# A two-layer graph transformer step on one core: statistics, one-hots, router and some orders rearranged

## The chip, the cores and the metric

The kernel runs on one core of one Trainium2 chip. The metric is device microseconds (us) of one execution; the median of the runs is given. Engines are named as in the profile: PE is TensorE, DVE VectorE, ACT ScalarE, POOL GpSimd, SP SyncE, which issues DMAs.

## The reference, cut to what matters

256 tokens (x is 256x512 fp32) with 4096 edges between them go through two layers. LN is layer norm over the 512 features.

```
layer 0: xn = LN(x)
  x += A @ (xn @ Wg) + b          A: 0/1 adjacency of the edges, both ways, + identity,
                                  scaled by deg**-0.5 of row and of column
     + linear_attention(xn) @ Wp + bp       8 heads of 64, feature map elu(t) + 1
  x += gqa(LN(x)), weights of 1 of 3 experts   chosen by a router:
                                  argmax(relu(mean over tokens @ w1 + b1) @ w2 + b2)
layer 1: xn = LN(x)
  x += relation_gnn(xn, exp(edge_weight - max)) + random_feature_attention(xn) @ Wo
  pooled = mean over tokens of x
  route = softmax(gelu(pooled @ w1 + b1) @ w2 + b2)    first 4: spatial expert, last 4: temporal
  sp = MHA(LN_s(x), weights[spatial]);  tm = LN_t(x) + causal MHA(LN_t(x), weights[temporal])
  x += cross_MHA(q from sp, k and v from tm)
  x += W2 gelu(W1 LN(x) + b1) + b2           512 -> 2048 -> 512
```

## The kernel before, in words

**Precision.** Most products of full precision are made of three fp32r products: each operand is split in a rounded high part and a low part, the difference. ScalarE rounds each quarter of a weight (128x512) to its high part (`round_quarter`, L1757). The low part is a subtraction, on GpSimd in `weight_low` (L2047), or on VectorE (L1228) for the quarters named in `LOW_ON_VECTOR`. Activations are split likewise; `turned_high` and `turned_low` do it for a transposed tile, `low_of` for whole chunks.

**Weights.** 34 weights of four quarters each stream from HBM in the order of `WEIGHTS` (mix_v, mix_k, mix_q, gnn, mix_p, ffn_q, ffn_k, ...; in layer 1's last part sp_q, sp_k, sp_v, tm_q, tm_k, ...) through a ring of raw slots (`wraw`), each free once its high and low parts are made. SyncE issues the transfers in this order (L482), with bias rows (L465) and columns between them. The split parts sit in four slots (`wh`, `wl`), free when the weight's last product is done. For ffn_q and sp_q, the quarters of every candidate expert are fetched before the route is known; all other routed weights are issued by SyncE only after it has read the route's index (`value_load` of `ridx`).

**Queues.** Each engine has its own instruction queue, written out by hand in one function per engine; order within an engine is the order of that text, and engines wait for each other on semaphores. PSUM has two accumulators and six banks that the jobs in `JOBS` take in turn. `keep_warm(n)` issues n products of the identity, two passes each, with no result that is used; they fill waits of TensorE (L550).

**Edge work.** Edges are taken in eight groups of 512. For each, one-hot matrices of sources and targets are made, on VectorE (`target_hots` L1194, `source_hots`, `plain_hots` L1217) and GpSimd (`source_hots`, L2062). Their products on TensorE count edges (`edge_group`, `late_counts`) and sum the gates (`edge_sums`). The plain groups in `PLAIN_ORDER` (6, 7, 5) carry counts only. The counts give the adjacency, its degree sum (L1511), the power of the degrees on GpSimd (L2104), and then the adjacency product (L984). GpSimd also adds two bias rows to X (L2098), between the last edge work and this power.

**Layer 0's attention.** Products of keys and values are copied by `diagonals` (L1274) into blocks from which the linear products are made (L793).

**Attentions.** ffn, sp, tm and cr are softmax attentions with heads in pairs: scores (L852), row maxima (L1356, L1359), exponents (L1816), transposed probabilities (L873, copied at L1370), values (L887). The inverted row sums of four heads are spread to 64 columns each by a broadcast copy (L1346), turned by TensorE (L900) and multiplied in; this happens twice in each attention. `spatial_low` (L1333) makes the low part of sp's output, from which cr_q is made (L578).

**Routers.** Both sum the tokens on TensorE, then make hidden layer, logits and an argmax on one partition (L1313 to L1324), which writes `ridx`. Each norm is `ln_stats` (L1180) and `ln_apply` (L1187) on VectorE, with the power of variance on GpSimd between them (L2037).

## Time and profile before

| | before |
|---|---|
| median of 3 runs | 341.87 us (341.69 to 342.08) |
| profiled execution | 341.91 us |
| its span | 340.1 us |
| PE busy | 321.3 us (94%) |
| PEld busy | 275.1 us (81%) |
| DVE busy | 231.3 us (68%) |
| ACT busy | 195.5 us (57%) |
| POOL busy | 196.6 us (58%) |
| moved by DMA | 45.93 MB, mean 135 GB/s |

The profile is of one execution. Its span goes from the first to the last recorded instruction, and the rest of the execution's time lies around it. Busy shares are averages over the whole span. The page also has the span in 40 slices, with the granted TensorE clock of each in tenths (39 of them show 9, that of 170 to 179 us shows 8), and the chain of waits that ended last.

### The profile page before, as it was taken

The page shows a single profiled execution, that of the slowest core. Times are in us where ns is not written, and L with a number is a line of the kernel's source. Part 1 is how long each engine was busy: PE and PEld are TensorE (multiplying, and loading weights), DVE is VectorE, ACT ScalarE, POOL GpSimd, SP SyncE. Part 2 cuts the span into 40 slices and gives each one's busy share as a digit, 9 for nine tenths or more (in the row PEclk, how much of TensorE's full clock was granted, in tenths as well). Part 3 has the DMA queues.
Part 4 walks back from the last instruction along what each step waited for, and adds up shares of the span by engine and source line. Part 5 has one row for each costly group of instructions (what it writes and reads, how often), then busy time and mean ns, then how long its engine had stood idle before and what let it go on. Part 6 is the DMA issues. An engine that isn't in the chain of part 4 may idle for free. (4 is left out here: it accounts for less than half of the span.)

```text
span 340.1 us, 6449 instructions
## 1 busy us (share of the span) xinstructions
PE 321.3 (94%) x2223; PEld 275.1 (81%) x2223; DVE 231.3 (68%) x422; ACT 195.5 (57%) x464; POOL 196.6 (58%) x172
## 2 busy tenths in 40 slices
PE   7999989999989999999989799999999989999996
PEld 7789767699766899977888579878799857899884
DVE  4999997649696613586587786165528888999700
ACT  3898959446993433342467893466726783475300
POOL 4888740145991582600246997384676981679900
PEclk9999999999999999999989999999999999999999
DMA  7970570039994071000038998043133551000000
GB/s 230 350 295 1 129 251 1 2 116 291 387 336 142 29 182 44 27 2 0 0 113 264 364 392 305 25 144 135 71 135 113 196 170 64 31 3 1 2 31 31
DMA packets 25842, 45.93 MB, mean 135 GB/s; under 512 B 3794, under 2 KB 3794, under 8 KB 25810
## 3 DMA queue, kind: packets, MB, share of 16 engines
q1 hardware_dynamic: 25522, 45.47, 40.2%
q8 instruction: 18, 0.29, 0.4%
q14 instruction: 14, 0.11, 0.1%
q10 hardware_dynamic: 288, 0.05, 0.1%
HBM read 44.99 MB, written 0.52 MB: 134 GB/s over the span
## 5 line engine op out<-in xcount | busy, mean ns | idle before, releaser
L2047 POOL TENSOR_TENSOR wl<-wraw,wh 128x512 fp32r<-128x512 f32 x123 | 166.3, 1352 | 59.5 <-ACT wh L1757 48.3
L1757 ACT CAST wh<-wraw 128x512 fp32r<-128x512 f32 (+1 forms) x136 | 77.6, 623 | 20.6 <-PE bank L569 6.9
L578 PE MATMUL bank<-XT,wh 128*128 128x256 f32 x208 | 51.5, 286 | 1.4 <-issue 0.6
L578 PE MATMUL bank<-XT,wl 128*128 128x256 f32 x208 | 50.9, 283 | 0.0
L578 PEld LDWEIGHTS bank<-XT,wh 128*128 128x128 f32 x208 | 39.8, 191 | 2.8 <-issue 1.4
L578 PEld LDWEIGHTS bank<-XT,wl 128*128 128x128 f32 x208 | 39.8, 191 | 0.0
L2037 POOL TENSOR_TENSOR rstd<-ve,half 128x1 f32<-128x1 f32 x14 | 8.2, 589 | 46.9 <-DVE ve L1182 43.0
L1816 ACT ACTIVATE PR<-bank,nmax 128x256 f32<-128x256 f32 (+1 forms) x64 | 28.9, 468 | 6.0 <-DVE nmax L1356 3.1
L585 PE MATMUL bank<-XT,wh 128*128 128x256 f32 x208 | 28.7, 283 | 0.0
L585 PEld LDWEIGHTS bank<-XT,wh 128*128 128x128 f32 x208 | 26.6, 192 | 0.0
L565 PE MATMUL bank<-wh,XT 128*128 128x512 f32 x56 | 22.8, 408 | 1.5 <-POOL wl L2047 1.5
L1370 DVE COPY PT<-bank 128x512 f32<-128x512 f32 (+1 forms) x32 | 19.7, 646 | 5.0 <-PE bank L873 5.0
L565 PE MATMUL bank<-wl,XT 128*128 128x512 f32 x56 | 22.0, 393 | 0.0
L550 PE MATMUL bank<-ident 128*128 128x128 f32 x114 | 17.7, 313 | 1.7 <-POOL half L2067 1.7
L1228 DVE TENSOR_TENSOR wl<-wraw,wh 128x512 fp32r<-128x512 f32 x13 | 15.1, 1200 | 5.9 <-ACT wh L1757 5.9
L550 PEld LDWEIGHTS bank<-ident 128*128 128x128 f32 x114 | 16.6, 227 | 1.9 <-POOL half L2067 1.7
L1359 DVE TENSOR_REDUCE nmax<-bank 128x2 f32<-128x512 f32 x24 | 15.1, 682 | 3.1 <-PE bank L852 3.1
L887 PE MATMUL bank<-PT,V 128*64 128x256 f32 (+1 forms) x128 | 16.5, 378 | 0.1
L873 PE MATMUL bank<-ident,PR 128*128 128x128 f32 x120 | 16.3, 276 | 0.0
L569 PE MATMUL bank<-wh,XT 128*128 128x512 f32 x56 | 15.2, 392 | 0.0
L873 PEld LDWEIGHTS bank<-ident,PR 128*128 128x128 f32 x120 | 13.3, 141 | 1.6 <-ACT PR L1816 0.2
L565 PEld LDWEIGHTS bank<-wh,XT 128*128 128x128 f32 x56 | 10.5, 188 | 5.0 <-POOL wl L2047 2.8
(314 smaller groups left out, 717.4 us busy)
## 6 DMA issues: line engine op xcount, KB each, us to landing
wraw<-in_weights SPq DMA_DIRECT2D x88, 256.0 KB, 5.9
wraw<-in_sp_w SPq DMA_DIRECT2D x28, 256.0 KB, 4.6
wraw<-in_ffn_w SPq DMA_DIRECT2D x24, 256.0 KB, 6.6
wraw<-in_tm_w SPq DMA_DIRECT2D x16, 256.0 KB, 7.1
rslot<-in_rows SPq DMA_DIRECT2D x9, 256.0 KB, 6.4
X<-in_x SPq DMA_DIRECT2D x2, 256.0 KB, 3.2
router_w<-in_routers SPq DMA_DIRECT2D x1, 512.0 KB
out<-ZN SPq DMA_DIRECT2D x2, 256.0 KB, 2.0
```

The lines of the kernel that those rows point to most:

```text
L550: mm(ps[:, 0:P], ident[:, :], ident[:, :], start=True, stop=True)
L565: mm(ps[:, :], src[0][:, c, token(t)], part, start=begin and c == i == 0, stop=False)
L569: last = mm(ps[:, :], src[1][:, c, token(t)], parts(quarter(w, c))[0], start=False, stop=c == DC - 1)
L578: mm(ps[:, f * N:(f + 1) * N], part[:, token(2 * (j % 2) + f)], src[0][:, c, :], start=begin, stop=False, skip_group_check=True)
L585: last = mm(ps[:, f * N:(f + 1) * N], parts(quarter(w, c))[0][:, token(2 * (j % 2) + f)], src[1][:, c, :], start=False, stop=c == DC - 1, ...
L873: last = transpose(ps[:, token(i)], PR[:, h % 4, q * N + k * P:q * N + (k + 1) * P], ident[:, :])
L887: last = mm(acc[p // 2][s, at + skip:at + N], V[:, t, p, s], PT[:, h % 4, t * N:(t + 1) * N - skip], start=at == t == 0, stop=at > 0 and t ...
L1228: v.tensor_tensor(lo, raw(k), hi.bitcast(F32), ALU.subtract).then_inc(low_done[1], 1)
L1370: v.tensor_copy(PT[:, h % 4, 0:w], bank(f"{name}.t{h}")[:, 0:w]).then_inc(read_of(f"{name}.t{h}"), 1)
L1757: s.copy(parts(k)[0], raw(k, choice)).then_inc(high_done, 1)
L1816: last = s.activation(PR[:, h % 4, t * N:t * N + keys], bank(f"{name}.s{h}")[:, t * N:t * N + keys], ACT.Exp, bias=nmax[:, h, t:t + 1], ac ...
L2047: g.tensor_tensor(lo, raw(k, choice), hi.bitcast(F32), ALU.subtract).then_inc(low_done[0], 1)
```

## The change

`LOW_ON_VECTOR` gets three more quarters: the third of mix_k and the fourth of ffn_q and of sp_q. `rstd` gets two more columns, so that the powers of two norms don't share cells; three semaphores are new. SyncE reads the temporal index ahead of sp_v's transfers instead of sp_k's.

```diff
-LOW_ON_VECTOR = [4 * WEIGHTS.index(w) + c for w, cs in (("mix_v", (1, 3)), ("mix_k", (3,)), ("mix_q", (1, 3)), ("ffn_k", range(DC)),
+LOW_ON_VECTOR = [4 * WEIGHTS.index(w) + c for w, cs in (("mix_v", (1, 3)), ("mix_k", (2, 3)), ("mix_q", (1, 3)), ("ffn_q", (3,)), ("ffn_k", range(DC)),
+                                                        ("sp_q", (3,)),
...
-        rstd = sb("rstd", [P, NT])
+        rstd = sb("rstd", [P, 2 * NT])
...
-                if w == "sp_k":
-                    index["tm"] = nc.sync.value_load(ridx[0:1, 3:4], min_val=0, max_val=K1 - 1)
...
+                    index["tm"] = nc.sync.value_load(ridx[0:1, 3:4], min_val=0, max_val=K1 - 1)
```

TensorE: more padding ahead of the gate's transpose and less behind it; mix_v's first products wait for one token tile at a time; the counts are split; products of edge group 7 go between the steps of the first router. The second router's sums over tokens are taken of X times the inverted deviation, with one product of ones and the scaled negative mean behind them, instead of the normalised tile; its padding and order differ. up_0 can start on one chunk of the features.

```diff
-                for c in range(DC + LAG):
+                for t in range(NT):
+                    high_out(pe, f"xT0.{t}")
+                    for c in range(LAG):
+                        pe.wait_ge(high_done, quarter(w, c) + 1)
+                        mm(pss[t][:, :], src[0][:, c, token(t)], parts(quarter(w, c))[0], start=c == 0, stop=False)
+                for c in range(LAG, DC + LAG):
...
-                            mm(pss[t][:, :], src[0][:, c, token(t)], parts(quarter(w, c))[0], start=c == 0, stop=False)
-                    if c < LAG:
-                        continue
+                            mm(pss[t][:, :], src[0][:, c, token(t)], parts(quarter(w, c))[0], start=False, stop=False)
...
-            def fresh_features(w, jobs, src, high, low):
+            def fresh_features(w, jobs, src, high, low, first=None):
...
+                    if first and i == 0:
+                        first()
+                        for j in range(2):
+                            features_with_high(pss[j], w, src, j, (0,), True)
+                        high(0)
+                        for j in range(2):
+                            features_with_high(pss[j], w, src, j, (1,), False)
+                        continue
...
-            def late_counts():
...
-                ps = take("cnt.late")
-                for g in PLAIN_ORDER:
+            def late_counts(ps, gs):
...
+                for g in gs:
...
-                last.then_inc(full_of("cnt.late"), 1)
...
-            def edge_sums(g, cs):
+                if g == PLAIN_ORDER[-1]:
+                    last.then_inc(full_of("cnt.late"), 1)
...
+            def edge_sums(g, cs, ts=range(NT)):
...
-                    for t in range(NT):
+                    for t in ts:
...
-                            if name in ("sp", "cr"):
-                                pe.wait_ge(q_low, 2 * (name == "cr") + h // 4 + 1)
+                            if name == "cr":
+                                pe.wait_ge(q_low, h // 4 + 1)
...
-            keep_warm(8)
+            keep_warm(13)
...
-            keep_warm(9)
+            keep_warm(2)
...
-            for t in range(NT):
-                high_out(pe, f"xT0.{t}")
...
-            late_counts()
+            counts = take("cnt.late")
+            late_counts(counts, PLAIN_ORDER[:-1])
...
+            late_counts(counts, PLAIN_ORDER[-1:])
...
-            to_features("xT1", XN, LN_FFN)
-            edge_sums(7, range(1))
+            turn_tile("xT1", XN, LN_FFN, 0)
+            edge_sums(7, range(1), range(1))
+            turn_tile("xT1", XN, LN_FFN, 1)
+            edge_sums(7, range(1), range(1, NT))
+            edge_sums(7, range(1, 2))
...
+            edge_sums(7, range(2, 3), range(1))
...
-            edge_sums(7, range(1, EG))
+            edge_sums(7, range(2, 3), range(1, NT))
+            edge_sums(7, range(3, EG))
...
-            keep_warm(8)
...
-            for t in range(NT):
-                pe.wait_ge(ln_out, 2 * LN_X3 + t + 1)
...
+            def pool_tokens(t):
...
+                stored(pe, f"per_o.{t}")
+                pe.wait_ge(mean_scaled, t + 1)
...
-                    last = mm(sums[:, c:c + 1], XN[:, t, token(c)], V[:, 0, 0, P:P + 1], start=t == c == 0,
-                              stop=t == NT - 1, skip_group_check=True)
-                if t == 0:
-                    keep_warm(2)
-            last.then_inc(full_of("r1.sum"), 1)
+                    mm(sums[:, c:c + 1], X[:, t, token(c)], rstd[:, t:t + 1], start=t == c == 0, stop=False,
+                       skip_group_check=True)
+                return mm(sums[:, 0:DC], V[:, 0, 0, P:P + 1].broadcast_to([P, P]),
+                          pool_t[:, t, 0:1].broadcast_to([P, DC]), start=False, stop=t == NT - 1, skip_group_check=True)
...
+            pool_tokens(0)
+            keep_warm(4)
+            pool_tokens(1).then_inc(full_of("r1.sum"), 1)
+            keep_warm(2)
+            router_hidden(1)
+            pe.wait_ge(ln_out, 2 * LN_X3 + NT)
...
-            router_hidden(1)
+            router_logits(1)
...
-            router_logits(1)
...
-                           lambda i: stored(pe, f"xT4.{i}"))
+                           lambda i: stored(pe, f"xT4.{i}"), lambda: pe.wait_ge(first_chunk, 1))
```

VectorE: the statistics of the first norm come first, the two normalised tiles stand around the gate's maxima, and the low parts of xT0 ahead of the gate's exponent; mix_k's low parts come ahead of the second group's target hots; plain hots move behind the diagonals, the last group behind `linear_out`. The spread (L1346) is a maximum over an axis of one element instead of a copy. `spatial_low` takes its half j, one half ahead of tm's last head and one behind its probabilities. The second router's norm reads X as copied by ScalarE. sp's weights for keys are scaled when they are rounded, so its queries go unscaled from the bank to their high and low parts.

```diff
-            def weight_low(w):
+            def weight_low(w, choice=None):
...
-                        v.tensor_tensor(lo, raw(k), hi.bitcast(F32), ALU.subtract).then_inc(low_done[1], 1)
+                        if w == "sp_k":
+                            v.scalar_tensor_tensor(lo, raw(k, choice), SCALE, hi.bitcast(F32), ALU.mult, ALU.subtract)\
+                                .then_inc(low_done[1], 1)
+                        else:
+                            v.tensor_tensor(lo, raw(k, choice), hi.bitcast(F32), ALU.subtract).then_inc(low_done[1], 1)
...
-            def spatial_low():
...
-                for j in range(2):
...
+            def spatial_low(j):
...
+                job = f"sp_o.{j}"
+                dve.wait_ge(split_high, 5 + j)
+                for f in range(2):
...
-                    v.tensor_copy(spread(j).rearrange("p t (h n) -> p t h n", n=64),
-                                  rprob[:, :, hs].unsqueeze(3).broadcast_to([P, NT, 4, 64])).then_inc(sums_inverted, 1)
+                    v.tensor_reduce(spread(j).rearrange("p t (h n) -> p t h n", n=64),
+                                    rprob[:, :, hs].unsqueeze(3).broadcast_to([P, NT, 4, 64]).unsqueeze(4), AX.X, ALU.max)\
+                        .then_inc(sums_inverted, 1)
...
+            for t in range(NT):
+                dve.wait_ge(x_loaded[t], 16)
+                ln_stats(LN_IN0, t, X)
...
-            dve.wait_ge(dst_ready, 1)
-            for t in range(NT):
-                dve.wait_ge(x_loaded[t], 16)
-                ln_stats(LN_IN0, t, X)
+            ln_apply(LN_IN0, 0, X, XN)
...
-            for t in range(NT):
-                ln_apply(LN_IN0, t, X, XN)
+            ln_apply(LN_IN0, 1, X, XN)
+            for t in range(NT):
+                turned_low("xT0", XT, t)
...
-            for t in range(NT):
-                turned_low("xT0", XT, t)
...
+            dve.wait_ge(dst_ready, 1)
...
+            weight_low("mix_k")
...
-            weight_low("mix_k")
...
-            plain_hots(6)
...
-            for g in PLAIN_ORDER[1:]:
+            for g in PLAIN_ORDER[:-1]:
...
+            plain_hots(PLAIN_ORDER[-1])
...
+            dve.wait_ge(route_ready, 1)
+            weight_low("ffn_q", v.value_load(ridx[0:1, 0:1], min_val=0, max_val=K0 - 1))
...
-            for t in range(NT):
-                filled(dve, f"per_o.{t}")
-                ln_stats(LN_X3, t, bank(f"per_o.{t}")[:, :].unsqueeze(1).broadcast_to([P, NT, D]))
+            def sums_of(t):
+                return bank(f"per_o.{t}")[:, :].unsqueeze(1).broadcast_to([P, NT, D])
...
+            def pooled_mean(t):
...
+                dve.wait_ge(ln_rstd, 2 * LN_X3 + t + 1)
+                v.scalar_tensor_tensor(pool_t[:, t, 0:1], mv[:, t, 0:1], -1.0, rstd[:, t:t + 1], ALU.mult, ALU.mult)\
+                    .then_inc(mean_scaled, 1)
...
-            for t in range(NT):
-                ln_apply(LN_X3, t, bank(f"per_o.{t}")[:, :].unsqueeze(1).broadcast_to([P, NT, D]), XN)
-                normed_variance(t)
+            filled(dve, "per_o.0")
+            ln_stats(LN_X3, 0, sums_of(0))
+            pooled_mean(0)
+            stored(dve, "per_o.0")
+            ln_apply(LN_X3, 0, X, XN)
+            filled(dve, "per_o.1")
+            ln_stats(LN_X3, 1, sums_of(1))
+            normed_variance(0)
+            pooled_mean(1)
+            stored(dve, "per_o.1")
+            ln_apply(LN_X3, 1, X, XN)
+            normed_variance(1)
...
-                v.tensor_scalar(ZN[:, t, :], XN[:, t, :], rstd[:, t:t + 1], None, ALU.mult).then_inc(ln_out, 1)
+                v.tensor_scalar(ZN[:, t, :], XN[:, t, :], rstd[:, NT + t:NT + t + 1], None, ALU.mult).then_inc(ln_out, 1)
...
+            dve.wait_ge(route_ready, 2)
+            weight_low("sp_q", v.value_load(ridx[0:1, 2:3], min_val=0, max_val=K1 - 1))
...
-            for j in range(2):
-                scaled_query(f"sp_q.{j}", j, lambda c: scol[:, c:c + 1])
-            for j in range(2):
-                query_low("sp", j)
+            v.tensor_scalar(scol[:, DC:2 * DC], scol[:, DC:2 * DC], SCALE, None, ALU.mult).then_inc(key_bias, 1)
+            dve.wait_ge(key_bias, 1)
+            for j in range(2):
+                job = f"sp_q.{j}"
+                dve.wait_ge(q_high, 2 * SPLIT_SCORES.index("sp") + j + 1)
+                for f in range(2):
+                    c = 2 * j + f
+                    last = v.scalar_tensor_tensor(QR[1][:, c, :], bank(job)[:, f * N:(f + 1) * N], scol[:, c:c + 1],
+                                                  QR[0][:, c, :].bitcast(F32), ALU.add, ALU.subtract)
+                last.then_inc(read_of(job), 1)
...
-            attention("tm", lambda: value_row(1, "tm_v"), behind_probs=spatial_low)
+            attention("tm", lambda: value_row(1, "tm_v"), lambda: spatial_low(0), lambda: spatial_low(1))
```

ScalarE: two rounded quarters of mix_v and the first tile of xT0 go ahead of the gate's exponent. Rounding is an activation with a scale. A Gelu whose result isn't used stands ahead of the router. X is copied from the bank once the statistics are there.

```diff
-                s.copy(parts(k)[0], raw(k, choice)).then_inc(high_done, 1)
+                scale = SCALE if WEIGHTS[i] == "sp_k" else 1.0
+                s.activation(parts(k)[0], raw(k, choice), ACT.Copy, scale=scale).then_inc(high_done, 1)
...
-            def shifted(job, dst, bias, j, scale=1.0):
+            def shifted(job, dst, bias, j, scale=1.0, first=None):
...
+                    if f and first:
+                        last.then_inc(first, 1)
...
-            def query_high(name):
+            def query_high(name, bias=None):
...
+                    if bias:
+                        filled(act, f"{name}_q.{j}")
+                        shifted(f"{name}_q.{j}", QR[0], bias, j).then_inc(q_high, 1)
+                        continue
...
+            for c in range(2):
+                round_quarter(quarter("mix_v", c))
+            turned_high("xT0", XT, [0])
...
-            for c in range(2):
-                round_quarter(quarter("mix_v", c))
-            turned_high("xT0", XT)
+            turned_high("xT0", XT, [1])
...
-            for t in range(NT):
-                act.wait_ge(ln_out, 2 * LN_X3 + t + 1)
+            act.wait_ge(params_loaded, 16 * 7)
+            s.activation(hid_c[:, :], column("r1_b1"), ACT.Gelu)
+            for t in range(NT):
+                act.wait_ge(ln_var, 2 * LN_X3 + t + 1)
...
-            query_high("sp")
+            act.wait_ge(scol_loaded, 16)
+            query_high("sp", lambda c: scol[:, c:c + 1])
...
-            act.wait_ge(scol_loaded, 16)
+            act.wait_ge(key_bias, 1)
...
-                shifted(f"xT4.{j}", XT[0], lambda c: column("nm_b", c), j, lambda c: column("nm_w", c))\
+                shifted(f"xT4.{j}", XT[0], lambda c: column("nm_b", c), j, lambda c: column("nm_w", c),
+                        None if j else first_chunk)\
```

GpSimd: the first norm's powers go ahead of the source hots. mix_p's low parts go ahead of the adds to X, which now wait for all the plain hots.

```diff
+                    at = NT * (n == LN_Z) + t
...
-                    g.tensor_tensor(rstd[:, t:t + 1], ve[:, t:t + 1], half[:, 0:1], ALU.pow).then_inc(ln_rstd, 1)
+                    g.tensor_tensor(rstd[:, at:at + 1], ve[:, t:t + 1], half[:, 0:1], ALU.pow).then_inc(ln_rstd, 1)
...
+            rsqrt(LN_IN0)
...
-            rsqrt(LN_IN0)
...
+            weight_low("mix_p")
+            pool.wait_ge(hots_plain, len(PLAIN_ORDER))
...
-            pool.wait_ge(hots_plain, 1)
-            weight_low("mix_p")
```

## Rows read from the trace of the kernel before

**Rows 1.** Windows view: each engine's busy us (x count), granted clock, DMA share, GB/s.

```profile
162.90:173.90 11.00, 9.78 (x71) 9.05 (x70) 7.97 (x26) 7.10 (x14) 1.73 (x3) 0.84 0.00 0
```

**Rows 2.** Timeline, 0 to 17 us: start, duration, operation [idle before, releaser].

```profile
0.75 0.89 SPq L449 DMA_DIRECT2D X<-in_x  x2
...
4.50 0.69 DVE L1180 BATCH_NORM_STATS2 bn<-X 128x6 f32<-128x512 f32 x1
...
6.90 1.16 DVE L1187 TENSOR_SCALAR XN<-X,mv,rstd 128x512 f32<-128x512 f32 x2
...
9.76 1.63 PE L624 MATMUL bank<-wh,XT 128*128 128x512 f32 x6
...
16.95 0.50 PE L565 MATMUL bank<-wh,XT 128*128 128x512 f32 x1 [0.58 <-POOL wl L2047]
```

**Rows 3.** The page's DMA issues: KB each, median us from issue to landing.

```profile
X<-in_x SPq DMA_DIRECT2D x2, 256.0 KB, 3.2
```

**Rows 4.** Timeline, 33 to 58 us.

```profile
33.40 6.05 POOL L2098 TENSOR_TENSOR X<-X,rslot 128x512 f32<-128x512 f32 x4
...
38.35 2.56 DVE L1217 TENSOR_SCALAR PR<-iota,edge_f 128x256 bf16<-128x256 bf16 x8
...
43.91 2.03 PE L793 MATMUL bank<-KV,Q 128*128 128x130 f32 x16 [1.71 <-DVE KV L1274]
...
57.92 0.70 PE L984 MATMUL bank<-ZN,XN 128*128 128x512 f32 x1
```

**Rows 5.** Timeline, first router to ffn_k.

```profile
79.49 0.62 ACT L1757 CAST wh<-wraw 128x512 fp32r<-128x512 f32 x1 [2.43 <-DMA wraw<-in_ffn_w]
...
80.89 0.39 PE L578 MATMUL bank<-XT,wh 128*128 128x256 f32 x1 [0.37 <-DVE wl L1228]
```

**Rows 6.** Instructions of the spread: duration ns min/median/max, first and last start.

```profile
L1346 DVE COPY big<-rprob x8: 426/964/1407, 99.5 to 277.4; 128x512 f32<-128x512 f32 x8
```

**Rows 7.** Timeline, ffn's reductions and spread, sp_o's corrections.

```profile
81.53 0.69 DVE L1547 TENSOR_REDUCE rowsum<-att 128x2 f32<-128x512 f32 x1
...
101.00 0.66 PE L900 MATMUL bank<-ident,big 128*128 128x128 f32 x4 [0.87 <-DVE big L1346]
...
102.97 0.75 DVE L1346 COPY big<-rprob 128x512 f32<-128x512 f32 x1
...
241.63 1.65 DVE L1333 SCALAR_TENSOR_TENSOR XT<-bank,scol,XT 128x256 fp32r<-128x256 f32 x4
...
243.38 0.36 PE L578 MATMUL bank<-XT,wh 128*128 128x256 f32 x1 [0.62 <-issue]
```

**Rows 8.** Timeline, second router to the spatial scores.

```profile
162.91 1.95 PE L550 MATMUL bank<-ident 128*128 128x128 f32 x16
...
169.23 1.28 ACT L1961 ACT_TABLE_LOAD   x1
...
169.54 3.36 PE L550 MATMUL bank<-ident 128*128 128x128 f32 x16
...
169.91 0.97 DVE L1419 TENSOR_SCALAR K<-bank,col 128x256 f32<-128x256 f32 x2
...
170.53 0.30 ACT L1961 ACTIVATE r<-r 1x8 f32<-1x8 f32 x1
...
172.14 0.16 DVE L1324 TENSOR_SCALAR ridx<-r 1x2 int32<-1x2 f32 x1
...
173.66 2.48 SPq L482 DMA_DIRECT2D wraw<-in_sp_w  x4
...
187.78 2.59 ACT L1757 CAST wh<-wraw 128x512 fp32r<-128x512 f32 x4 [1.47 <-DMA wraw<-in_tm_w]
...
192.07 1.10 PE L852 MATMUL bank<-KR,QR 64*128 64x256 f32 x14 [1.67 <-DVE KR L1410]
```

**Rows 9.** Timeline, up_0.

```profile
289.98 0.83 PE L550 MATMUL bank<-ident 128*128 128x128 f32 x6
...
291.24 0.36 PE L578 MATMUL bank<-XT,wh 128*128 128x256 f32 x1 [0.42 <-ACT XT L1837]
```

18 lines of the change are left out of this document (8 added, 10 removed).

## Prediction

> **What bounds the kernel now.** I read the page first: TensorE is busy for 321.3 of 340.1 us and the last chain runs on it alone from 291 us on. So the question is where TensorE waits and what work could fill the wait. The table of stretches then shows where it isn't dense: the stage of the second router, 162.9 to 173.9 us, where the granted clock also averages 0.84 [rows 1]. Last I went along TensorE's timeline and took each start that comes late, with its releaser. Eight places carry the case:
> - the start: the first real product of mix_v begins at 9.76, after statistics that start at 4.50 behind the edge work and a normalised tile at 6.90 [rows 2]. X itself is there sooner: issued at 0.75 [rows 2], 3.2 us to landing [rows 3].
> - mix_k: TensorE waits at 16.95 for the third quarter's low part from GpSimd [rows 2].
> - the linear attention: it waits 1.71 us before 43.91 for the diagonal blocks. VectorE made eight plain one-hots (2.56 us) just ahead of them [rows 4].
> - the first router: TensorE waits at 80.89 for a quarter of ffn_k that ScalarE could only round at 79.49, having waited 2.43 us for its transfer [rows 5].
> - the spread of the inverted sums: 0.87 us of wait at 101.00; the copy ahead of it takes 426 to 1407 ns, eight times in the kernel [rows 6, 7].
> - cr_q: late at 243.38, behind four corrections of sp_o that end at 243.28 [rows 7].
> - the second router and the stage behind it: TensorE starts spatial scores at 192.07 after 1.67 us of wait [rows 8].
> - up_0: late at 291.24 [rows 9].
>
> **The change, part by part.** The profiled execution is 341.91 us, its span 340.1, so 1.8 lie around the span; the median of the runs is 341.87, and I reckon against 341.91.
>
> *Start.* X lands at about 3.95 (0.75 + 3.2), so the first statistics can start about 0.6 sooner than 4.50 [rows 2, 3]. The first normalised tile follows at about 6.1 instead of 6.90, and ScalarE takes the tile before the exponent. The keep-warm products move from behind the gate's transpose to ahead of it: 13 and 2 instead of 8 and 9, so their sum falls by two, and they end by then. Mix_v starts at about 8.85: -0.9. ScalarE's third and fourth rounded quarters bound this from below. The edge reduction and the cast that were first now fit behind statistics; nothing waits for them before 6.3.
> *mix_k.* The third low part goes to VectorE, which makes it as soon as its own rounding is done. TensorE has this quarter at about 15.35 instead of 16.95, then waits up to 0.5 for the fourth, whose transfer isn't moved. Net lead behind mix_k: 1.15. VectorE pays one more subtraction and puts the second group's target hots behind both; that is hidden, since in before it stood in GpSimd's way at that point.
> *Diagonals.* VectorE arrives at about the same time as before and no longer has 2.56 us of plain hots in front; the copies run from 39.6 and end near 41.1. TensorE is there at 40.9. Linear products start at 41.2 instead of 43.91: -2.7 [rows 4]. The moved hots are then made while GpSimd is idle, since mix_p's low parts have gone ahead of the adds to X: I count 1.6 for eight, an estimate below the 2.56 that eight took beside GpSimd's adds [rows 4].
> *The adds to X.* Here part of that is given back. The four adds (6.05 for four, 1.5 each) now wait for the last plain hots, at about 48.2, and end between 53.7 and 54.2. VectorE's add of the identity reads SBUF twice beside them, and GpSimd's power of the degrees is queued behind them. The degree sum comes at 53.9 to 54.4; the adjacency product starts at about 56.1 instead of 57.92 [rows 4]. **Term one: -1.8.** Bounds: -1.0 (adds and VectorE block each other throughout), -2.6 (they don't, and TensorE keeps its lead). I take the value that the chain through the degrees gives, nearer the lower bound's side than TensorE's own.
> *First router.* Edge products now stand in three waits of TensorE, so it gains about 1.0 there; ffn_q's last low part on VectorE takes another 0.3 off. But the ffn_k transfer is issued only after the route, which doesn't move against the adjacency product. The wait at 80.89 grows by what was gained [rows 5]. **Term two: 0**, bounds 0 and -1.0.
> *Spread by a reduction over one element.* No row shows such a reduction with 512 results. Rows from both sides: a reduction of 512 elements from SBUF takes 0.69 while GpSimd works [rows 7], and the copy it replaces takes 0.43 at best, 1.41 at worst [rows 6]. I take 0.69, as it is the same amount read on the same engine. Six of the eight are exposed. In ffn: 1.41 and 0.75 become 0.69, -0.78 [rows 6, 7]. In cr, two copies either side of the median 0.96: -0.55 [rows 6]. In the second halves of sp and tm the copy runs at the minimum 0.43, so it costs +0.26 each, of which 0.1 is slack: +0.42. **Term three: -0.9**, bounds -2.0 (0.5 each) and +1.0 (1.0 each).
> The Trainium skill speaks against this edit: its page "VectorE: DVE Perf Modes", section on the perf-mode tiers, has fp32 copies from SBUF at twice the rate of a reduction, which has one rate only. The 0.43 against 0.69 in the rows agree with it; by that rule alone, without the copies that were held up, all six would lose 0.26 each and the term would be +1.5.
> *Corrections of sp_o.* Two of the four (1.65 us in all) move ahead of the last head copies, where VectorE was idle for 5 us. Cr_q needs both banks; TensorE's own values end near 243.0, so of 0.8 it gets **-0.55** (term four; the reduction's share is in term three). Bounds -0.3, -0.8 [rows 7].
> *Second router.* Statistics are followed at once by the scaled mean; TensorE sums X itself, at about 165.2 for the second tile, and the hidden layer starts at 166.75, some 1.0 sooner. The eight keep-warm products ahead of it (16 passes, 1.95 us at 162.91) are replaced by useful ones and four. The Gelu table is loaded earlier. The Exp table (1.28 us at 169.23) then loads at about 168.15 and the exponent could run at 169.45, but VectorE's shift of xT3.1 (0.97 us at 169.91) now starts at 169.1 and ends at 170.1, so the reciprocal comes at 170.1 instead of 170.95: the route is 0.85 earlier [rows 8].
> The Trainium skill, page "ScalarE: Activation LUTs", section on what ACT_TABLE_LOAD costs, counts a drain of 1380 ns on top of a load of 1283. Here the exponent starts at 170.53, 0.02 behind the load, so the trace doesn't bear the drain out. By the page the exponent would wait until 170.8 and the route would gain 0.1.
> SyncE issued the first sp_k transfer at 173.66, 1.36 after the route at 172.30, with two indices read one after the other [rows 8]. One is moved behind sp_v, about 0.55 saved: that transfer is 1.4 earlier. The queries' rounding comes straight from the bank, without the two 1.7 us subtractions that GpSimd held up. What then ends last is again the transfer of tm_q, on which ScalarE waits at 187.78 before it can round the keys [rows 8]. It moves with sp_k's, as more than 3 us of transfers are in flight. **Term five: -1.4** at 192.07, bounds -0.8 (the moved index read delays tm_q by 0.55) and -1.7. The last low part of sp_q on VectorE saves TensorE 0.9 at 180, which the same wait takes back. The added key bias scaling and ScalarE's scaled rounding (same 0.62 each) lie in that wait too.
> *up_0.* It can start after the first of two activations, but not before the keep-warm products are through. Their last end is at 290.81, and back-to-back products overlap a little, so I count 290.65 instead of 291.24: **-0.6** (term six), bounds -0.4 and -0.7 [rows 9].
>
> Sum: -1.8 + 0 - 0.9 - 0.55 - 1.4 - 0.6 = -5.25; 341.91 - 5.25 = 336.66, so 336.6.
>
> **Rivals.**
> *The clock falls at a worse moment.* In before 16 keep-warm passes took 3.36 us at 169.54, against 1.95 for 16 at 162.91: 0.21 and 0.11 to 0.12 each, the levels 1.2 and 2.4 GHz [rows 8]. It fell after a stretch of single-column products and idle bits, and it fell on padding. If it falls 2 us sooner, the eight passes of the hidden layer, the transposes and the logits (18 passes) cost 0.1 more each, 1.8 in all: term five is gone and the time is 338.0 to 338.4. For it: more single-column products there now, and less padding. Against: less idle time.
> *TensorE keeps what it gains.* The adds to X don't hold the degrees and the ffn_k transfer isn't what binds: 0.8 and 1.0 more, 334.8. Against: ScalarE's 2.43 us wait [rows 5].
> *The router terms come to nothing.* Terms one and five are given back to transfers; three, four and six stay: 339.9. Against: the 1.71 us wait at 43.91 is plainly behind VectorE's queue [rows 4].
> *Slower: the one-element reduction closes a group per element.* At c us each the six exposed ones change the time by 6c - 5.04 (5.04 is the six copies with the slack: 1.41 + 0.75 + 1.93 + 0.86 + 0.1). The other terms are -4.35. It is slower by 0.7 from c = 1.68 on; at 2.0 the time is 344.5. For it: no row has more than four results. Against: the reduction with two results costs 0.69, inside the range of the copies of as many elements [rows 6, 7].
>
> **Chances and range.** 0.2% of the time is 0.7 us, about what a measurement of this kernel can tell from none. Forecast 0.50, clock 0.25, keeps its gains 0.12, router terms lost 0.06, slow reduction 0.04, and 0.03 for something that I don't see. All but the last two are faster: 0.92; same 0.03, slower 0.05. Range 334.8 to 339.4: from the better rival to the worse ones, with the late end for terms at their poorer bounds together.
>
> **What would show it.** Statistics near 3.9; mix_v near 8.85; linear products near 41.2 with no long wait; the adjacency product near 56.1, behind the degree power; a longer wait at ffn_k's last quarter; reductions of 0.69 in the spread beside GpSimd; route 0.85 sooner than the first term shifts it, first sp_k transfer 0.8 behind it; spatial scores about 3.9 sooner than 192.07 in all (terms one, three's -0.78 and five). The forecast is wrong if the half-clock stretch covers the hidden layer, if the reductions take over 1 us, or if the adds to X end after 55.

## The result, and the profile after

The changed kernel's median was 339.77 us (338.59 to 341.03, 5 runs) against 341.69 (341.04 to 342.08, 5 runs) for the kernel before: ratio 0.9936, 95% interval 0.9911 to 0.9961. Faster, but by 1.9 us where 5.25 were forecast, and outside the range by 0.4. The changed kernel scatters more than the kernel before. Run twice more it gave 338.69 and 338.01; over all its 17 runs the median is 338.78 (336.10 to 341.03), and over 63 runs of the kernel before 342.28 (341.04 to 345.00). So the gain is about 3.5 us. The median of all 17 lies inside the forecast's range and that of the first five outside it, so that much is luck of the draw; but 3.5 us is still 1.7 less than was forecast. The forecast itself, 336.6, lies near the lower end of the single runs. Three runs are more than 1.5% above the fastest of their kernel and are left out of the ratios below (two of e1, its profiled one among them, and one of e5); without them the two medians would be 338.98 and 337.04.

The page of the changed kernel, its first profiled execution (340.40 us, span 338.6):

```profile
span 338.6 us, 6447 instructions
PE 322.4 (95%) x2215; PEld 275.3 (81%) x2215; DVE 228.6 (68%) x426; ACT 196.6 (58%) x467; POOL 191.5 (57%) x169
```

TensorE is as busy as before in a shorter span. I followed the same starts on TensorE as in the prediction. Times are starts in us; "third" is the third execution profiled of the unedited changed kernel (337.01 us, span 335.22). The forecast's column is worked out from its terms.

| start of | before | after, first | after, third | forecast |
|---|---|---|---|---|
| mix_v | 9.76 | 10.04 | 8.62 | 8.85 |
| linear products | 43.91 | 44.44 | 41.49 | 41.2 |
| adjacency product | 57.92 | 59.49 | 56.56 | 56.1 |
| ffn's scores | 88.70 | 89.92 | 86.81 | 86.9 |
| transposes xT2, behind ffn | 112.92 | 113.31 | 110.23 | 110.3 |
| spatial scores | 192.07 | 191.72 | 188.36 | 188.1 |
| cr_q | 243.38 | 242.86 | 239.48 | 239.3 |
| up_0 | 291.24 | 289.74 | 286.36 | 286.0 |
| end of span | 340.08 | 338.60 | 335.22 | 334.8 |

The third execution follows the forecast to within 0.5 us all the way. The first is 3 us behind the third at the linear products, and still so at the end; what was forecast for the later stages it mostly gets. The same program did both. What differs is what TensorE did in its first 8 us. Timeline of the first execution, TensorE (start, duration, operation, [idle before]):

```profile
1.69 5.91 PE L551 MATMUL bank<-ident 128*128 128x128 f32 x26 [1.69 <-POOL half L2132]
7.40 0.42 PE L944 MATMUL bank<-ident,gmax 128*128 128x128 f32 x1
```

and VectorE in the same execution:

```profile
3.83 0.69 DVE L1204 BATCH_NORM_STATS2 bn<-X 128x6 f32<-128x512 f32 x1 [3.83 <-DMA X<-in_x]
7.86 0.29 DVE L1465 TENSOR_REDUCE gmax<-bank 128x1 f32<-128x128 f32 x1 [1.27 <-PE bank L944]
8.26 0.54 DVE L1211 TENSOR_SCALAR XN<-X,mv,rstd 128x512 f32<-128x512 f32 x1
11.08 1.17 DVE L1473 TENSOR_TENSOR ewr<-ew,ewr 128x32 fp32r<-128x32 f32 x1
12.29 3.52 DVE L1256 TENSOR_TENSOR wl<-wraw,wh 128x512 fp32r<-128x512 f32 x2
```

The statistics start at 3.83, as forecast against 4.50 [rows 2]. But the 26 padding passes take 5.91 us, about 0.22 us each, which is the pace of the half clock (the prediction has 0.21 against 0.11 to 0.12). The trace's record of the granted clock begins, at full speed, only at 7.76; in the kernel before it was 5.06. The windows view shows 1.00 for the stretch ahead of that moment, since nothing is on record there, so the pace of the passes is the check: four passes from 7.61 on take 0.69. The gate's transpose stands behind them, VectorE waits 1.27 us for it, and its second normalised tile, which e5 below makes at 6.66, comes at 8.26. Its two low parts of mix_v then take 3.52 us together. The same two rows in the second execution profiled of the unedited kernel, where the clock rose at 5.42:

```profile
9.97 1.17 DVE L1473 TENSOR_TENSOR ewr<-ew,ewr 128x32 fp32r<-128x32 f32 x1
11.17 1.29 DVE L1256 TENSOR_TENSOR wl<-wraw,wh 128x512 fp32r<-128x512 f32 x2
```

GpSimd's row of the first execution over the same stretch:

```profile
10.91 4.36 POOL L2112 TENSOR_TENSOR wl<-wraw,wh 128x512 fp32r<-128x512 f32 x3 [0.70 <-ACT wh L1810]
```

and its rows of the second:

```profile
9.79 1.29 POOL L2112 TENSOR_TENSOR wl<-wraw,wh 128x512 fp32r<-128x512 f32 x1 [0.48 <-ACT wh L1810]
12.31 3.05 POOL L2112 TENSOR_TENSOR wl<-wraw,wh 128x512 fp32r<-128x512 f32 x2 [1.23 <-ACT wh L1810]
```

With the early rise VectorE's two subtractions fall into GpSimd's pause from 11.08 to 12.31 and take 1.29 together. With the late one they stand beside the second and third of GpSimd's three, which begin at 12.29 and 13.65, and take 3.52. VectorE's queue has hardly a pause from there up to the diagonals (1.1 us of idle time in all from 8 us on, in both executions), so no pause takes the delay back. Two later rows, first execution and then second:

```profile
21.14 1.17 DVE L1485 TENSOR_TENSOR ew<-ew 128x32 f32<-128x32 f32 x1
31.45 1.50 DVE L1291 SCALAR_TENSOR_TENSOR K<-PR,PT 128x512 f32<-128x512 f32 x2
```

```profile
18.80 0.19 DVE L1485 TENSOR_TENSOR ew<-ew 128x32 f32<-128x32 f32 x1
28.51 1.50 DVE L1291 SCALAR_TENSOR_TENSOR K<-PR,PT 128x512 f32<-128x512 f32 x2
```

The lag between the two queues is 1.12 us ahead of mix_v's low parts and 3.36 behind them. Mix_k's low parts then take 1.44 against 2.39 and bring it to 2.40, the small subtraction above puts 0.98 on it, the rows between take 0.44 off, and from the row at 31.45 on it is 2.94. So VectorE arrives 3 us late:

```profile
44.44 0.80 PE L805 MATMUL bank<-KV,Q 128*128 128x130 f32 x5 [0.72 <-DVE KV L1302]
59.49 0.70 PE L996 MATMUL bank<-ZN,XN 128*128 128x512 f32 x1 [0.81 <-DVE XN L1542]
```

against, in the second execution,

```profile
41.50 2.03 PE L805 MATMUL bank<-KV,Q 128*128 128x130 f32 x16 [0.41 <-DVE KV L1302]
56.55 3.70 PE L996 MATMUL bank<-ZN,XN 128*128 128x512 f32 x8 [0.83 <-DVE XN L1542]
```

A delay of 1.1 us at mix_v (10.04 against 8.93) has become 2.9 at the linear products, and stays. The Trainium skill, page "SBUF — State Buffer", section on who interferes with whom, says that a VectorE instruction with two SBUF inputs contends with a GpSimd instruction that reads SBUF; these rows agree with it, 1.29 against 3.52 us for the same two instructions.

### The profile page after: what moved, and what is told of

It reads as the page before. It is cut to its first block and busy times, and to the rows that moved or that the text cites. A ratio compares the mean times of both kernels' runs of the same rounds, so it can differ in the third digit from the quotient of the medians.

```text
span 338.6 us, 6447 instructions
## 1 busy us (share of the span) xinstructions
PE 322.4 (95%) x2215; PEld 275.3 (81%) x2215; DVE 228.6 (68%) x426; ACT 196.6 (58%) x467; POOL 191.5 (57%) x169
## 5 line engine op out<-in xcount | busy, mean ns | idle before, releaser
L2112 POOL TENSOR_TENSOR wl<-wraw,wh 128x512 fp32r<-128x512 f32 x120 | 161.2, 1343 | 64.1 <-ACT wh L1810 54.3
L1810 ACT ACTIVATE wh<-wraw 128x512 fp32r<-128x512 f32 (+1 forms) x136 | 78.4, 629 | 21.4 <-PE bank L570 6.9
L551 PE MATMUL bank<-ident 128*128 128x128 f32 x102 | 17.0, 326 | 1.7 <-POOL half L2132 1.7
L1256 DVE TENSOR_TENSOR wl<-wraw,wh 128x512 fp32r<-128x512 f32 x12 | 12.5, 1082 | 3.3 <-ACT wh L1810 3.3
```

The lines of the kernel that those rows point to most:

```text
L551: mm(ps[:, 0:P], ident[:, :], ident[:, :], start=True, stop=True)
L1810: s.activation(parts(k)[0], raw(k, choice), ACT.Copy, scale=scale).then_inc(high_done, 1)
L2112: g.tensor_tensor(lo, raw(k, choice), hi.bitcast(F32), ALU.subtract).then_inc(low_done[0], 1)
```

## The experiments

All ratios are to the kernel before on the same chip. The total of one kernel varies by 1.6 to 5.8 us from run to run, so I read each edit first from its place in the trace, and only then from the median. "Rise" is the moment at which the clock's record of the profiled execution begins at full speed. "Late" below means a rise after 7 us.

| run | median (range), runs | ratio (95%) | rise | mix_v | linear products | adjacency product |
|---|---|---|---|---|---|---|
| changed, first | 339.77 (338.59 to 341.03), 5 | 0.9936 (0.9911 to 0.9961) | 7.76 | 10.04 | 44.44 | 59.49 |
| e7, changed again | 338.69 (336.10 to 339.01), 6 | 0.9880 (0.9849 to 0.9910) | 5.42 | 8.93 | 41.50 | 56.55 |
| e15, changed, third | 338.01 (336.64 to 339.80), 6 | 0.9865 (0.9821 to 0.9908) | 4.70 | 8.62 | 41.49 | 56.56 |
| e8, before again | 342.85, 1 | | 7.74 | 10.78 | 44.89 | 58.93 |
| e1, padding | 340.26 (336.64 to 342.08), 8 | 0.9915 (0.9879 to 0.9952) | 10.28 | 12.17 | 46.58 | 61.66 |
| e2, start | 338.69 (337.49 to 340.42), 6 | 0.9906 (0.9879 to 0.9933) | 5.49 | 9.71 | 42.55 | 57.77 |
| e3, middle | 341.11 (338.20 to 342.94), 12 | 0.9972 (0.9946 to 0.9998) | 4.63 | 8.62 | 43.44 | 57.59 |
| e4, copy | 339.05 (337.95 to 339.57), 6 | 0.9910 (0.9890 to 0.9930) | 5.91 | 9.16 | 41.48 | 56.54 |
| e5, untied | 338.12 (336.39 to 342.21), 6 | 0.9889 (0.9852 to 0.9927) | 6.20 | 8.85 | 41.91 | 56.97 |
| e6, route | 337.10 (335.58 to 337.69), 6 | 0.9839 (0.9811 to 0.9867) | 6.27 | 9.33 | 42.42 | 57.32 |
| e9, three edits | 336.64 (335.61 to 338.98), 6 | 0.9825 (0.9792 to 0.9857) | 6.22 | 8.86 | 42.13 | 57.18 |
| e14, three edits again | 337.37 (335.75 to 338.28), 6 | 0.9835 (0.9792 to 0.9878) | 7.64 | 9.54 | 41.71 | 56.77 |
| e10, mix_k | 338.53 (336.95 to 340.64), 6 | 0.9878 (0.9846 to 0.9911) | 7.30 | 9.82 | 42.81 | 58.22 |
| e12, index | 337.22 (336.54 to 341.45), 6 | 0.9874 (0.9830 to 0.9918) | 4.58 | 8.67 | 41.93 | 56.99 |
| e13, three edits, mix_k | 336.96 (335.42 to 338.36), 6 | 0.9826 (0.9784 to 0.9868) | 6.00 | 8.76 | 41.62 | 56.85 |
| e16, three edits, gate | 338.41 (335.78 to 340.07), 6 | 0.9867 (0.9819 to 0.9915) | 5.29 | 8.59 | 41.26 | 56.30 |
| e11, before with the reduction | 341.60 (340.38 to 343.49), 12 | 0.9967 (0.9947 to 0.9987) | 6.91 | 10.38 | 44.48 | 58.52 |

**e1, the padding alone.**

```diff
-            keep_warm(13)
+            keep_warm(8)
...
-            keep_warm(2)
+            keep_warm(9)
```

> The changed kernel with the padding at the start as before: 8 keep-warm calls ahead of the gate's transpose and 9 behind it, instead of 13 and 2. Theory A (the 26 padding passes run at the lower clock, so the gate's transpose comes late at 7.40, VectorE waits 1.27 us for it with its second normalised tile behind it, and its queue carries this to the diagonals): transpose at about 6.1, second tile at about 7.1, diagonals and linear products 1.0 to 1.3 sooner than 44.44, time 1.0 to 1.2 under the changed kernel's, about 338.6. Rival B (VectorE's third mix_k low part and the new order of its low parts cost the time, the wait for the transpose is taken back later): linear products within 0.4 of 44.44, time 339.5 or more. Rival C (the adds to X set the adjacency product): linear products sooner, the adjacency product still at 59.5.

The linear products came at 46.58, later than in any other run. The transpose came at 6.12 and the second tile at 7.03, as theory A had it, and yet mix_v started at 12.17. TensorE's rows say why:

```profile
1.70 3.79 PE L551 MATMUL bank<-ident 128*128 128x128 f32 x16 [1.70 <-POOL half L2132]
6.12 0.48 PE L944 MATMUL bank<-ident,gmax 128*128 128x128 f32 x1 [0.64 <-DVE gmax L1461]
6.39 4.03 PE L551 MATMUL bank<-ident 128*128 128x128 f32 x18
12.17 1.17 PE L625 MATMUL bank<-wh,XT 128*128 128x512 f32 x4
```

With the statistics first the gate's maxima come later, so 8 calls run out before them. TensorE idled 0.64 us, and in this execution the clock rose only at 10.28, so that the 18 passes behind the transpose took 4.03 us. Another run of the same kernel took 336.64, the profiled one 342.08. The theory was half of it: the padding holds VectorE, but it also keeps TensorE busy until the clock rises, and a gap in it was followed by the latest rise of all. One execution doesn't prove that the gap was the cause. Both low parts of mix_v again stood beside GpSimd's here, at 14.43 and 16.18, and took 1.82 and 1.77: a second execution with the doubling that the first profile shows.

**e2, the whole start of before** (padding, orders on VectorE, ScalarE and GpSimd, the third mix_k quarter).

> The changed kernel with the whole start of before (padding, order of statistics, tiles and low parts, exponent, GpSimd's powers, third mix_k low part on GpSimd). Theory A or B alike: VectorE reaches the diagonals about 2.7 sooner, near 39.6, since the plain hots stay behind them; linear products at 41.2 to 41.6, adjacency product near 56.5, time about 337.0, that is 2.7 under the changed kernel's. If this equals the run with the padding alone, A is the whole of it and B falls; the difference of the two is what the order and the moved quarter cost. Rival C (the adds to X and the order behind the diagonals set the adjacency product): linear products at 41.5, but adjacency product later than 58 and time over 338.5.

The linear products came at 42.55 with no wait of TensorE ahead of them, 1.05 behind the changed kernel at the same rise (5.49 and 5.42), the adjacency product 1.22 behind. So the new start is worth 1.1 to 1.2 where the clock rises early. The expectation, which held it for a loss, fell. The medians don't separate the two (338.69 each, on different chips).

**e3, the middle of before.**

```diff
+            plain_hots(6)
             source_hots(4)
...
-            late_counts(counts, PLAIN_ORDER[:-1])
+            late_counts(counts, PLAIN_ORDER)
             heads_to_features("mix")
-            late_counts(counts, PLAIN_ORDER[-1:])
...
-            weight_low("mix_p")
-            pool.wait_ge(hots_plain, len(PLAIN_ORDER))
```

> The changed kernel with the middle of before: plain hots of group 6 ahead of the diagonals, the last group ahead of the heads, all counts in one place, GpSimd's adds to X ahead of mix_p's low parts and of the last hots. Theory A or B (the middle is right and the start wrong): the late start now meets the plain hots too; linear products at 46.5 or later, time 1 to 2 above the changed kernel's, 341 to 342. Rival C (the moved adds and the late last group cost more than the diagonals give): adjacency product before 59 and time 339.3 or less.

```profile
43.44 1.80 PE L805 MATMUL bank<-KV,Q 128*128 128x130 f32 x14 [2.60 <-DVE KV L1301]
```

TensorE waits 2.60 us again, with an even earlier rise than e15's (4.63 and 4.70) and the same mix_v. The middle is worth 1.95 at the linear products and 1.03 at the adjacency product: about half is given back, as forecast. The expectation of 46.5 or later had come from the first profile's late rise and missed. The median fell into its 341 to 342, probably for another reason: the mean granted clock of a run is on record, and five of the twelve have 0.983 to 0.985, as few other runs do. The four runs at 0.993 or more have a median of 338.94, those five one of 342.34.

**e4, the copy, and e11, the reduction alone.** e4 puts `tensor_copy` back in the changed kernel, e11 puts `tensor_reduce` in the kernel before.

> The changed kernel with the broadcast copy in the spread instead of the reduction over one element. By the forecast: ffn's two copies take 0.8 us more in sum and cr's 0.5 more, the second halves of sp and tm 0.26 to 0.5 less each; time 0.5 to 0.9 above the changed kernel's, 340.3 to 340.7. Rival (the reduction gains nothing net, as sp and tm lose what ffn and cr gain): within 0.3 of the changed kernel's.

> The kernel before with one edit: the spread as a reduction over one element. By the forecast's term three: every reduction 0.69, ffn's two copies of 1.1 to 1.4 and 0.75 become 0.69 each, scores of ffn to xT2 0.8 shorter (24.22 to 23.4), cr 0.5 shorter, tm's second spread 0.26 longer; in sum 0.8 to 1.2 under the kernel before, ratio 0.9965 to 0.9975. Rival (the queues behind it take it back): ratio within 0.999 to 1.001.

The eight spreads, instructions of that line (ns min/median/max), in the changed kernel and then in e4:

```profile
L1373 DVE TENSOR_REDUCE big<-rprob x8: 685/686/687, 100.8 to 276.6; 128x512 f32<-128x512 f32 x8
```

```profile
L1373 DVE COPY big<-rprob x8: 427/966/1445, 97.4 to 275.5; 128x512 f32<-128x512 f32 x8
```

The reduction takes the 0.69 of the forecast each time, whatever GpSimd does. From ffn's scores to xT2 it is 23.39 against 24.26 in e4, in the second halves of sp and of tm 2.66 and 2.41 against 2.42 and 2.16, and from cr_q to up_0 46.88 against 47.48. In sum 0.87 - 0.24 - 0.25 + 0.60 = 0.98 for the reduction; the forecast was 0.9. e11's ratio, 0.9967, is 1.1 us, and in its trace ffn's stretch is 23.43 against the 24.22 of before. e4's median stayed under its expectation, which was set against the changed kernel's first runs; against e7 (338.69) it is 0.36 higher. That those first runs were a poor draw is likely, and not shown.

**e5, untied.** 11 keep-warm calls ahead of the transpose, both tiles ahead of VectorE's wait for it, the exponent behind both tiles of xT0.

```diff
-            ln_apply(LN_IN0, 0, X, XN)
+            for t in range(NT):
+                ln_apply(LN_IN0, t, X, XN)
             filled(dve, "gateT")
...
-            ln_apply(LN_IN0, 1, X, XN)
```

> The changed kernel with 11 keep-warm calls instead of 13 ahead of the gate's transpose, VectorE's second normalised tile ahead of its wait for that transpose, and ScalarE's exponent behind both tiles of xT0. Theory A: VectorE's second tile at 6.8 whatever the clock does, mix_v's first product at 9.2 at most 9.8, linear products at 41.5 to 42.5 even for a late rise, median 0.5 to 1.0 under the changed kernel's. Rival (the wait for the transpose isn't what carries the delay, the slow products are): no gain, linear products as late as in the changed kernel at the same rise, within 0.3 in the median.

The second tile came at 6.66. The median of the six is 0.57 under e7's, that of the five behind the ratio 1.65, and the intervals of the two ratios overlap: undecided by itself. At its own rise (6.20) the edit also shows nothing, 41.91 beside 41.48 to 42.42 with the changed start. The plainer evidence is in the trace of e14, whose start is the same and whose clock rose at 7.64 (its two other edits come after 160 us):

```profile
1.70 5.06 PE L551 MATMUL bank<-ident 128*128 128x128 f32 x22 [1.70 <-POOL half L2132]
6.55 0.42 PE L944 MATMUL bank<-ident,gmax 128*128 128x128 f32 x1
9.54 1.18 PE L625 MATMUL bank<-wh,XT 128*128 128x512 f32 x4
41.71 2.03 PE L805 MATMUL bank<-KV,Q 128*128 128x130 f32 x16
```

A rise as late as in the changed kernel's first execution (7.76), and the linear products at 41.71 instead of 44.44. This sets one execution against one. The changed start has been profiled in six executions where nothing up to the adjacency product differs (first, e7, e15, e4, e6, e12): for rises of 4.58 to 6.27 the linear products lie between 41.48 and 42.42, in no strict order with the rise, and the one late rise gave 44.44. Between, with mix_k's edit, stands e10: 7.30 and 42.81, with one of mix_v's two low parts at 1.78. This looks like a step and not a slope: a later rise costs this start little as long as the low parts stay clear of GpSimd's. With one late execution of the unedited start, that is argued and not shown.

**e6, the route.** VectorE's shift of xT3.1 stands behind the second route instead of between its exponent and its reciprocal; ScalarE no longer waits for it.

```diff
-            route(1, K1, 2, lambda: scale_shift("xT3.1", xsf, 1, "ns_w", "ns_b").then_inc(full_form, 1))
-            dve.wait_ge(split_high, 1)
-            scale_shift("xT3.0", xsf, 0, "ns_w", "ns_b").then_inc(full_form, 1)
+            route(1, K1, 2)
+            for j in range(2):
+                dve.wait_ge(split_high, 1 + j)
+                scale_shift(f"xT3.{j}", xsf, j, "ns_w", "ns_b").then_inc(full_form, 1)
```

> The changed kernel with VectorE's shift of xT3.1 (two instructions, 1.0 us) behind the second route instead of between its exponent and its reciprocal; ScalarE shifts its own copy of that chunk first. In the changed kernel's profile the exponent's sum was there at 170.22 and the reciprocal started at 171.22. Theory D (the shift in VectorE's queue is what holds the route, not the table load): the route 0.8 to 1.0 sooner against the logits, sp_q's wait 0.8 shorter, spatial scores 0.8 sooner, median 0.6 to 1.0 under the changed kernel's. Rival (the transfer of sp_k and tm_q or the rounding takes it back): sp_q sooner, spatial scores unmoved, median within 0.3.

The chain of the route in the changed kernel's first execution:

```profile
169.83 0.30 ACT L2023 ACTIVATE r<-r 1x8 f32<-1x8 f32 x1
```

```profile
170.31 0.99 DVE L1447 TENSOR_SCALAR K<-bank,col 128x256 f32<-128x256 f32 x2 [0.71 <-PE bank L729]
171.22 0.14 DVE L1344 RECIPROCAL r<-r 1x1 f32<-1x1 f32 x1
172.40 0.16 DVE L1352 TENSOR_SCALAR ridx<-r 1x2 int32<-1x2 f32 x1
```

and in e6:

```profile
168.23 0.15 DVE L1344 RECIPROCAL r<-r 1x1 f32<-1x1 f32 x1 [1.04 <-ACT r L2022]
169.42 0.16 DVE L1352 TENSOR_SCALAR ridx<-r 1x2 int32<-1x2 f32 x1
171.21 1.18 PE L649 MATMUL bank<-XT,wh 128*128 128x256 f32 x8 [0.43 <-ACT wh L1809]
```

In the changed kernel the reciprocal waits for the shift, and the shift for transposes that ran at half clock. From xT2 to the route it is 59.09 there and 58.14 in e6, 0.95 less; sp_q's wait falls from 1.44 to 0.43. But 0.37 of the 0.95 lie ahead of the logits, where nothing was edited: the half-clock stretch began 0.54 later behind xT2 in e6. Behind the logits, where the edit acts and for which 0.8 to 1.0 was expected, it is 3.14 against 2.56, so 0.58. And where no half-clock stretch lies ahead of the route, the unedited order needs only 58.25 (e7 and e12) or 58.26 (e3), 0.1 more than the edited one. All five runs with the edit show 58.13 or 58.14, wherever the stretch lies: the edit makes the route independent of it, and is worth 0.1 to 0.6 by itself. The median is 1.6 under e7's on the same chip, more than the trace accounts for, and the intervals of the two ratios overlap a little.

**e12, the index.** The temporal index is read ahead of sp_k again.

> The changed kernel with the temporal index read ahead of sp_k again. By the forecast's term five: the first sp_k transfer is issued 1.36 instead of 0.83 behind the route and the scores come 0.5 later behind the route, median 0.5 above the changed kernel's. Rival (a transfer that lands 18.6 to 19.9 us ahead of the scores varies by more than this, and sp_k's isn't the one that binds): route to scores within 18.6 to 19.9 as in the other runs, median within 0.3.

From the route to the spatial scores it is 18.99, against 19.32, 19.16 and 19.06 in the three executions of the changed kernel; the kernel before shows 19.93 and 18.58. The rival held: the first transfer is issued 1.37 instead of 0.83 behind the route, and nothing of it is to be seen at the scores. (The median, 337.22, is 1.5 under e7's and not within 0.3; the runs scatter over 4.9 us.)

**e10, mix_k.** The third low part goes back to GpSimd, and VectorE's low part of mix_k behind the target hots of group 1.

> The changed kernel with mix_k's third low part back on GpSimd and VectorE's low part of mix_k behind the target hots of group 1. By the forecast: TensorE waits 0.6 to 1.6 for this quarter in mix_k, which then hides behind the chain of VectorE, so mix_q's first product 0.6 to 1.1 later and linear products 0 to 0.6 later at the same rise of the clock; median 0 to 0.6 above the changed kernel's. Rival B (VectorE is what bounds the stage up to the diagonals, so its added 0.7 to 0.9 us cost more than TensorE gains): linear products 0.5 or more sooner, median 0.3 to 0.8 under the changed kernel's.

With a rise at 7.30 the linear products came at 42.81, and the median is that of the changed kernel (338.53 and 338.69). No run has this edit at an early rise beside an otherwise unedited kernel, so this one is open; e13 has it on top of the three edits.

**e9 and e14, three edits together** (e5, e6, and the copy in tm's second spread alone), **e13** (these with mix_k's third low part on GpSimd), **e16** (these with the gate's two small operations behind mix_v's low parts), **e7, e8 and e15** (unedited kernels again).

> The changed kernel with three edits together: the route's shift of xT3.1 moved behind the route, the untied start (11 keep-warm calls, second tile ahead of the wait, exponent behind both tiles), and the copy again in the second spread of tm alone, where it takes 0.43 against the reduction's 0.69. By the earlier runs: 1.4 to 1.6 for the route, 0 to 0.6 for the start, 0.25 for the copy; median 336.5 to 337.2, lower than both kernels. Rival (the transfers of tm_q and the clock's fall set these stages, not the queues): no lower than the run with the route alone, 337.1 or more.

> The three edits together once more, unedited. If they hold: median 336.3 to 337.1, 1.5 or more under the changed kernel on the same chip. Rival (the first was a fortunate draw): 337.5 or more.

> The three edits together (untied start, shift behind the route, copy in tm's second spread) with mix_k's third low part back on GpSimd. Rival B (VectorE's added quarter is part of what delays the diagonals): linear products 0.4 or more sooner than in the run of the three edits at the same rise, median 0.3 or more lower. Theory A (only the rise of the clock and the two 1.8 us low parts of mix_v matter): linear products within 0.3, median within 0.3.

> The three edits together with the gate's two small operations on VectorE (0.17 and 1.18 us) behind mix_v's low parts instead of ahead of them. If they are what pushes the low parts beside GpSimd's: mix_v's low parts 1.2 sooner at 0.69 each, linear products 0.3 to 1.0 sooner at the same rise, median 0.2 to 0.8 under the run of the three edits. Rival (their 1.35 us are only moved, and the low parts then stand beside GpSimd's instead): no gain, low parts at 1.3 to 1.8, median within 0.3.

> The changed kernel once more, unedited. The run with the copy has the same instructions up to 98 us, and there the granted clock rose at 5.91 instead of 7.76 and the linear products came at 41.48 instead of 44.44. Theory A (the moment at which the clock rises differs from execution to execution, and this kernel's start passes it on through VectorE's queue, enlarged): linear products follow the rise, 41.3 to 42 for a rise before 6.2, over 44 for one after 7.5; the median of these runs lies between 338 and 339.7, with a spread of 2 us or more. Rival (the copy's run had another cause, and the changed kernel's own start is the one of its first profile): linear products within 0.4 of 44.44 whatever the rise, median 339.8.

> The kernel before once more, unedited. Theory A: the start of this kernel follows the clock's rise less, since its gate's transpose and both normalised tiles don't stand behind each other; linear products between 43.6 and 44.6 for a rise anywhere between 4.6 and 8. Rival: it follows it as the changed kernel does, 46 or more for a rise after 7.5.

> The changed kernel a third time, unedited. Theory A: linear products at 41.4 to 42.5 if the clock rises before 6.5, with mix_v's low parts on VectorE at 0.69 each; over 44 if it rises after 7.5, with one or both at 1.8. Median 338.3 to 339.5. Rival: no such relation.

e9 and e14 together have a median of 336.83 over 12 runs, 2.0 under the changed kernel's 338.78 over 17. e14 alone lies at 337.37, 0.6 under e15 on the same chip instead of the 1.5 expected, with overlapping intervals; that the version beats the kernel before by 1.7% is plain, that it beats the changed kernel rests on the two sets of runs together. e13 (336.96) is within 0.4 of e14, and its linear products (41.62, rise at 6.00) lie by e14's (41.71, rise at 7.64) and 0.5 ahead of e9's (42.13, rise at 6.22), so it stays open whether mix_k's quarter gains or loses a few tenths. e16 came no lower (338.41). Its low parts took 0.68 and, beside GpSimd, 1.74, and its linear products came at 41.26, the earliest of all but also at the earliest rise of these four: neither its expectation nor its rival held in full. e7 was as theory A said. e15 was so in its trace (41.49, low parts of 0.69), with a median 0.3 under the expected range. e8 came at 44.89, beyond the expected 43.6 to 44.6: the kernel before does follow a late rise, but doesn't enlarge the delay. A rise 2.68 later is 1.02 later at mix_v and 0.98 at the linear products.

## Why the prediction was wrong

**The step that failed** is in the term of the start: the sum of the keep-warm products "falls by two, and they end by then". It costed 26 passes ahead of the transpose as if the clock rose as in the one profile of before, and put the clock into the rivals only at the second router. The transpose behind them starts at 6.12, 6.46 and 7.40 in the three executions, with rises at 4.70, 5.42 and 7.76, and VectorE's second tile and all its queue stand behind the transpose. The late rise cost the kernel before 1.0 us (e8) and the changed one 2.9 (first profile against e7). What the forecast had at nothing is therefore VectorE's wait for the transpose, 1.27 us, and what follows from it: mix_v's two low parts at 3.52 instead of 1.29. Whether the other four of the first five runs had a late rise too isn't on record, as only one was profiled.

**Term one** (-1.8): -1.36 with an early rise (e7 -1.37, e15 -1.36), +1.57 in the first profile. Its parts were right in kind: start -1.2 (e2), middle -1.0 at the adjacency product (e3), 2.4 of the 2.7 at the linear products. These two don't add up, since each was measured with the other in place; either of them alone brought the kernel before only 0.15 (e2, 57.77 against 57.92) and 0.33 (e3, 57.59). The last step was 0.46 too good. In e15 the adds to X ended at 53.91 and the degree sum started at 54.29, both as forecast, although VectorE's two adds of the identity ahead of it took 1.23 beside GpSimd's (about 0.5 before). The adjacency product came 2.27 behind that start, and 2.26 in the kernel before; the forecast's 56.1 fits only the earliest of its own values for the sum, 53.9. In the first execution the adds ended at 56.84, past the 55 that the prediction had named as a sign of being wrong.

**Term two** (0): right in its bounds, and a draw. From the adjacency product to ffn's scores it is 30.78 before, and 30.43, 32.32 and 30.25 in the three executions of the changed kernel. The route didn't move against the adjacency product, as forecast, and ffn_q came 0.57 sooner behind it in all three. The wait of TensorE for ffn_k's last low part, 0.37 before, was then 0.72, 1.74 and 0.12, with the transfers:

```profile
80.12 0.39 PE L579 MATMUL bank<-XT,wh 128*128 128x256 f32 x1 [1.74 <-DVE wl L1256]
```

That is e7, where ScalarE had waited 2.71 us for the transfer, against 1.56 in e15.

**Term three** (-0.9): right, -0.98. The rule that the prediction weighed against it holds for the copies at 0.43; what decided was that other copies took up to 1.45, while the reduction took 0.69 in all eight places. That GpSimd's work beside the copies lengthened them fits these times and wasn't tested by itself.

**Term four** (-0.55): right. From tm's second spread to cr_q 2.08 before, 1.39 in each execution of the changed kernel, -0.69.

**Term five** (-1.4): too good. xT2 to the scores took 79.15 before and 78.41, 77.41 and 78.13 after: -0.7 and -1.0 with a half-clock stretch over the transposes, -1.7 in e7, which has none there. The forecast clock rival happened in part: the stretch moved from padding onto the transposes of xT3.1, and the route gained 0.13 and 0.15 in the first and third execution, 0.97 in e7. So the forecast's 0.85 was right only for an execution without that stretch, and the edit that frees the route of it is e6's. And the read index gave nothing (e12). The prediction also misreads what an exponent at 170.8 would do: that is 0.3 later than the 170.53 of before, so the route would have lost and not gained 0.1; the exponent in fact started 0.01 us behind its load (168.54 and 1.28, then 169.83).

**Term six** (-0.6): -0.46, cr's second spread to up_0 12.84 before and 12.38 after. The step was the padding's end, as put.

The sum of e15's parts is -1.36 - 0.53 - 0.80 - 1.02 - 0.19 - 0.98 + 0.02 = -4.86, where -5.25 was forecast. The other 1.8 us, from this execution's 337.01 to the median of 338.78, are scatter that no run takes apart. Part of it goes with the clock: the eleven runs with a mean granted clock of 0.994 or more have a median of 338.60, the six with 0.988 to 0.990 one of 339.39. Part of it doesn't. In e7 ffn_q to the scores took 17.92 instead of the 15.85 of e15, and although its half-clock stretch fell there (80.5 to 83.9), 1.6 of the 2.1 us were lost before it, in the wait for ffn_k above.

What stays open: what makes the rise late in one execution and early in another, which no edit here sets; and how often it is late, as only profiled executions show it. (A slip of no weight: the chances of the four faster outcomes add up to 0.93, not 0.92.)
